# Graph layer and mixture of experts on one core: table, first weights and last x made earlier, late table cut in nine, routing in one slot, end by halves

## The chip, the core and the metric

The kernel runs on one core of a Trainium2 chip. The metric is the time of one execution on the device in microseconds (us); the median of three executions of the kernel before is 581.52 us (580.76 to 582.16). TensorE, VectorE, ScalarE and GpSimd each run their own queue of instructions in order; SyncE issues most of the DMAs, GpSimd the indirect ones (scatters by row number).

## What is computed

6250 nodes with 256 features, 100000 edges, a small graph layer and then a feed-forward layer with 8 experts, of which each node uses 2:

```python
deg = jnp.zeros((num_nodes,)).at[col].add(1.0)
feats = jnp.concatenate([f_deg, f_bet, f_clo, f_eig], axis=-1)   # four functions of deg, 64 wide each
x = x + jax.nn.relu(feats @ W1 + b1) @ W2 + b2                   # graph layer
xn = layernorm(layernorm(x)) * gamma + beta
top_vals, top_idx = jax.lax.top_k(xn @ Wr + br, 2)
w = jax.nn.softmax(top_vals, axis=-1)
h = jax.nn.gelu(xn @ W1[e] + b1[e], approximate=False)           # per expert e, hidden 512
x = x + sum over the two experts of (h @ W2[e] + b2[e]) * w
```

## The kernel before

The order of everything is written out by hand, one block per engine, with semaphores (`S[...]`) between them.

**Counting and features** (to 88 us). VectorE and TensorE count the degrees; VectorE makes the features in three bf16 parts and SyncE writes them to `feat_dram` in one DMA, loads x of group 1 and then reads features back per group (`load_features`). TensorE runs 150 warming matmuls (`keep_warm`, results unused) meanwhile, and VectorE makes `w2l`, the low part of the second weights.

**Graph stage** (88 to 205 us). 49 tiles of 128 nodes, in seven groups of seven (`GROUP`). All four engines walk through numbered slots, `for slot in range(LAST_SLOT + 1)`, one new tile a slot. TensorE in a slot: `hidden` of the new tile, `gnn_out` of the one before, two transposes (`turn_u`) and `logits` for a group that is 10 to 15 slots old, and in slot 7g + `PLACE_SLOT` `places(g)`, eight matmuls over `both` that count how many rows each expert already has. VectorE in a slot: add the tile to x (L968) and its statistics (L970); in slots 7g + 7 and 7g + 8 `norm` and `refine`; in slots 16, 17, 18 and 19 of the group the routing, `route_first` (L842), `route_second` (L848), `route_mask` (L855, writes `both`) and `route_places` (L864, writes the row numbers `dest`). ScalarE does relu, the second normalization and copies out of PSUM. GpSimd scatters each group's normalized rows to `routed`, two scatters a tile (L518), as soon as `dest` is there.

x lies in a ring of five groups (`RINGS`); x of groups 5 and 6 is loaded when group 0 and group 1 have been scattered (`sent[0]`, `sent[1]`). In slot 54, behind `route_places(5)`, VectorE makes the early table (`table_counts`, `table_sums`, `table_rows`): from the counts of the first four groups it fixes the first 20 of the 56 slots of the next stage (expert, row, and which send must be over first). TensorE fills the slots after the last tile with warming matmuls.

**Expert stage** (from 205 us). 56 slots of 256 rows of one expert each. `layer1(s)` is 24 matmuls of 256 columns, `layer2(s)` 24 more; in TensorE's queue stand `layer1(s)`, `turn_x(s+1)`, `layer2(s-1)`. float32 precision is made of two parts each of weights and data: ScalarE copies the high part of the expert's first weights (`high_weights`, two slots ahead), VectorE subtracts for the low part (`low_weights`, one slot ahead), and splits x (`split_x`, L1017 and L1019) and h (`split_h`, L1028 and L1030) likewise. `layer1(s)` waits for `split_x(s)`, `layer2(s)` for `split_h(s)`. VectorE adds the bias (`bias_y`, L1047), ScalarE scales by the routing weight (`scale_y`, L662), GpSimd adds the rows to `out` with indirect DMAs (`send_y`, L545), two a slot. Before slot 0 TensorE runs 12 and 60 warming matmuls.

The other 36 slots come from the late table. VectorE makes it in two blocks: `late_counts` and `late_sums` ahead of slot 0's step, `late_rows` behind slot 1's. GpSimd scatters three tiles of group 5 (`BETWEEN`) and then alternates `send_y` with the tiles that are left. SyncE loads the slots' rows (`load_slot`), the first two once the early table and the scatters of four groups are done.

## Time and profile before

| | us |
|---|---|
| median of three executions (lowest, highest) | 581.52 (580.76, 582.16) |
| the profiled execution, its own time | 579.6 |
| its span, first to last instruction | 577.7 |
| TensorE busy in the span | 518.0 (90%) |
| VectorE busy | 465.8 (81%) |
| ScalarE busy | 394.7 (68%) |
| GpSimd busy | 319.0 (55%) |

The share of busy time says little by itself, since the stages have different limits. The stages are told apart by looking at stretches (busy time of each engine and TensorE's granted clock, as a share of full speed), and within a stretch by the instructions in order of time with the idle time ahead of each and what ended it. PE is TensorE, DVE VectorE, ACT ScalarE, POOL GpSimd.

### The profile page before, as it was taken

The numbers are of one execution on the slowest core, as the hardware profiler recorded it, in microseconds if no ns is written. First come the engines' busy times: TensorE is split into PE (matmuls) and PEld (weight loads), VectorE is DVE, ScalarE is ACT, GpSimd is POOL, SyncE is SP. The second block draws the span as 40 slices with busy tenths as digits, with TensorE's granted clock in tenths as the row PEclk, the third lists the DMA queues.
The fourth block names the chain that finished last, engine by engine and source line by source line (L and its number), as shares of the span: only waits on it lengthen the run. The fifth ranks groups of instructions, "written<-read, shape, count | busy, mean of one in ns | idle before, by whom it ended". The sixth has DMA issues, their size and how long they took to land.

```text
span 577.7 us, 16081 instructions
## 1 busy us (share of the span) xinstructions
PE 518.0 (90%) x4773; PEld 488.8 (85%) x4774; DVE 465.8 (81%) x1205; ACT 394.7 (68%) x912; POOL 319.0 (55%) x304
## 2 busy tenths in 40 slices
PE   1779879999979986899999999999999999999990
PEld 1659875777767986899999999999999999999990
DVE  5999997677757878888888888888887887888860
ACT  3999602665645565587887887887877878878850
POOL 5000010047777771788888687545956645655565
PEclk9999889999997999799999999999999999999996
DMA  3930038358984482476565566543654553445534
GB/s 68 276 116 2 2 86 260 106 149 268 314 273 159 133 272 69 99 169 131 123 119 94 97 104 89 86 73 64 109 83 73 91 82 83 72 76 94 88 42 51
DMA packets 58190, 68.50 MB, mean 119 GB/s; under 512 B 12963, under 2 KB 44909, under 8 KB 58014
## 3 DMA queue, kind: packets, MB, share of 16 engines
q0 software_dynamic: 20736, 27.13, 26.9%
q1 hardware_dynamic: 37406, 40.78, 24.8%
q8 instruction: 24, 0.39, 0.3%
q14 instruction: 24, 0.20, 0.1%
HBM read 31.52 MB, written 36.34 MB: 117 GB/s over the span
## 4 chain that ended last, share of the span: by engine, by line
PE 61%; DVE 19%; issue 6%; POOL 5%; DMA 5%; ACT 1%; DVEq 1%; POOLq 0%; ACTq 0%; SPq 0%
PE bank L1257 9%; PE bank L1258 9%; PE bank L1259 9%; PE bank L1274 8%; PE bank L1275 8%; PE bank L1273 8%; DVE arena L732 6%; POOL routed L518 5%; PE bank L1244 4%; PE bank L1177 3%; DVE arena L736 2%; DMA arena<-in_x_dram 2%; DMA routed<-arena,dest 1%; DVE xtl L1019 1%; DMA arena<-in_dst_dram 1%
## 5 line engine op out<-in xcount | busy, mean ns | idle before, releaser
L545 POOL DMA_INDIRECT out_dram<-arena,y_row x108 | 185.9, 1721 | 31.1 <-issue 28.5
L649 ACT ACTIVATE hbuf<-bank,b1cur 128x256 f32<-128x256 f32 (+1 forms) x224 | 97.7, 463 | 71.8 <-PE bank L1259 67.7
L518 POOL DMA_INDIRECT routed<-arena,dest x98 | 101.2, 1033 | 75.3 <-DVE dest L870 45.7
L1257 PE MATMUL bank<-xth,w1cur 128*128 128x256 f32 (+1 forms) x448 | 128.7, 287 | 9.5 <-DVE xtl L1019 9.4
L1273 PE MATMUL bank<-w2h,hth 128*128 x432 | 125.8, 291 | 1.8 <-DVE htl L1030 1.8
L1259 PE MATMUL bank<-xth,w1cur 128*128 128x256 f32 (+1 forms) x448 | 127.2, 284 | 0.0
L1258 PE MATMUL bank<-xtl,w1cur 128*128 128x256 f32 (+1 forms) x448 | 127.1, 284 | 0.0
L1274 PE MATMUL bank<-w2l,hth 128*128 x432 | 121.3, 281 | 0.0
L1275 PE MATMUL bank<-w2h,htl 128*128 x432 | 121.3, 281 | 0.0
L1257 PEld LDWEIGHTS bank<-xth,w1cur 128*128 128x128 f32 x448 | 86.4, 193 | 12.1 <-DVE xtl L1019 5.7
L1258 PEld LDWEIGHTS bank<-xtl,w1cur 128*128 128x128 f32 x448 | 86.6, 193 | 0.0
L1259 PEld LDWEIGHTS bank<-xth,w1cur 128*128 128x128 f32 x448 | 86.5, 193 | 0.0
L1273 PEld LDWEIGHTS bank<-w2h,hth 128*128 128x128 f32 x432 | 81.5, 189 | 2.0 <-issue 2.0
L1274 PEld LDWEIGHTS bank<-w2l,hth 128*128 128x128 f32 x432 | 81.6, 189 | 0.0
L1275 PEld LDWEIGHTS bank<-w2h,htl 128*128 128x128 f32 x432 | 81.3, 188 | 0.0
L1030 DVE TENSOR_TENSOR htl<-hbuf,hth 128x512 fp32r<-128x512 f32 (+1 forms) x112 | 75.4, 673 | 6.7 <-ACT hth L657 3.7
L529 POOL TENSOR_TENSOR fence<-fence 128x1 f32<-128x1 f32 x56 | 26.9, 480 | 82.0 <-DMA out_dram<-arena,y_row 57.0
L1010 DVE TENSOR_TENSOR w1cur<-w1r,w1cur 128x1024 fp32r<-128x1024 f32 x56 | 68.8, 1229 | 0.0
L643 ACT CAST w1cur<-w1r 128x1024 fp32r x56 | 58.3, 1043 | 4.0 <-DVE slot_row L954 3.5
L630 ACT ACTIVATE arena<-bank,gb 128x256 f32<-128x256 f32 (+1 forms) x112 | 56.2, 553 | 0.4
L1177 PE MATMUL bank<-arena 128*128 128x256 f32 x196 | 52.3, 390 | 0.0
L662 ACT ACTIVATE arena<-arena,weight 128x256 f32<-128x256 f32 x108 | 49.2, 508 | 4.0 <-DVE arena L1047 4.0
(212 smaller groups left out, 910.8 us busy)
## 6 DMA issues: line engine op xcount, KB each, us to landing
xg<-routed SPq DMA_DIRECT2D x52, 259.0 KB, 2.9
arena<-in_x_dram SPq DMA_DIRECT2D x6, 896.0 KB, 7.3
w2l<-in_L_ffn_W_dram SPq DMA_DIRECT2D x1, 4096.0 KB, 19.0
w1r<-in_L_ffn_W_dram SPq DMA_DIRECT2D x8, 512.0 KB, 5.3
out_dram<-arena SPq DMA_DIRECT2D x7, 512.0 KB, 4.8
routed<-pad_rows SPq DMA_DIRECT2D x9, 259.0 KB, 3.8
out_dram<-arena SPq DMA_DIRECT2D x6, 384.0 KB, 3.0
out_dram<-arena,y_row POOLq DMA_INDIRECT x108
```

The costliest lines, as they stand in the source:

```text
L518: pool.indirect_dma_start(out=routed[:, :], out_offset=bass.IndirectOffsetOnAxis(dest[0:rows, g % RINGS, k, j:j + 1], 0), in_=ring[g % RIN ...
L545: pool.indirect_dma_start(out=out[:, :], out_offset=bass.IndirectOffsetOnAxis(y_row[:, row, h:h + 1], 0), in_=ybuf[:, q, h, :], in_offset= ...
L649: act.activation(hbuf[:, b, m, 0:n], bank[2 + 2 * b + m // 2][:, (m % 2) * TILE:(m % 2) * TILE + n], ACT.Gelu, bias=b1cur[:, b, m:m + 1]). ...
L1010: dve.tensor_tensor(w1cur[:, b, 1, :], w1r[:, bass.ds(e * EW, EW)], w1cur[:, b, 0, :].bitcast(F32), ALU.subtract).then_inc(S["wcur_low"], 1)
L1030: dve.tensor_tensor(htl[:, b, m, 0:n], hbuf[:, b, m, 0:n], hth[:, b, m, 0:n].bitcast(F32), ALU.subtract).then_inc(S["htl_ready"], 1)
L1177: mm = pe.matmul(o, g_t[:, t % 2, k, :], w2g[:, k, :], start=False, stop=(k == KD - 1))
L1257: pe.matmul(o, w1cur[:, b, 0, cols], xth[:, b, k, 0:n], start=(k == 0), stop=False)
L1258: pe.matmul(o, w1cur[:, b, 0, cols], xtl[:, b, k, 0:n], start=False, stop=False)
L1259: mm = pe.matmul(o, w1cur[:, b, 1, cols], xth[:, b, k, 0:n], start=False, stop=(k == KD - 1))
L1273: pe.matmul(o, hth[:, b, k, tok], high, start=(k == 0), stop=False)
L1274: pe.matmul(o, hth[:, b, k, tok], low, start=False, stop=False)
L1275: mm = pe.matmul(o, htl[:, b, k, tok], high, start=False, stop=(k == KH - 1))
```

## The change

`last_x` is a new place for x of group 6, in `hbuf`, which the graph stage doesn't use; SyncE loads it in its third round, and VectorE waits for `sent[1]` itself before it writes group 6 into the ring. The features of group 0 (14 of 98 rows) are written and read back first, ahead of the rest and of x of group 1. The routing's three parts stand in slot 16 of a group and `places` in slot 17, so `LAST_SLOT` falls from 61 to 59. The early table is made in slots 39, 40 and 41, with its scratch space in `xg`. The first two slots' weights are made in slots 51 to 54 by ScalarE and VectorE. The late table's steps stand one each behind the expert steps 4 to 12. GpSimd scatters all of group 5 before the first send. In the last two slots `layer2` writes its halves into different PSUM banks, and bias, scaling and sending go by halves; ScalarE scales slots 52 and 53 one step earlier, ahead of the gelus. `low_weights` waits for `h_ps` in place of `h_ready`, which VectorE has already waited for.

```diff
-PLACE_SLOT = 19
+PLACE_SLOT = 17
-BETWEEN = 3
+BETWEEN = 7
...
+        last_x = hbuf[:, :, :, :].rearrange("p b k n -> p (b k n)")[:, 0:GROUP * D].rearrange("p (j d) -> p j d", d=D)
...
-            sp.dma_start(feat_dram.rearrange("r (h l) -> h r l", l=LO),
-                         fparts[:, :, :, :].rearrange("p q f l -> p (q f) l")).then_inc(S["feat_kept"], 16)
-            load_x(1)
+            sp.dma_start(kept[0:first], parts[0:first]).then_inc(S["feat_kept"], 16)
             sp.wait_ge(S["feat_kept"], 16)
             sp.wait_ge(S["bias_moved"], 48)
             load_features(0)
+            sp.dma_start(kept[first:HI], parts[first:HI]).then_inc(S["feat_kept"], 16)
+            load_x(1)
+            sp.wait_ge(S["feat_kept"], 32)
             load_features(1)
...
-                if g >= 3 and g + 2 < GROUPS:
-                    sp.wait_ge(sent[g - 3], 32 * GROUP)
-                    load_x(g + 2)
+                if g == 2:
+                    sp.wait_ge(S["consts"], 1)
+                    load_x(GROUPS - 1)
+                if g == 3:
+                    sp.wait_ge(sent[0], 32 * GROUP)
+                    load_x(RINGS)
...
             for slot in range(LAST_SLOT):
+                if slot == TILES + 2:
+                    act.wait_ge(S["early_table"], 1)
+                    act.wait_ge(S["w1_in"], 16 * E)
+                if slot in (TILES + 2, TILES + 4):
+                    s = (slot - TILES - 2) // 2
+                    e = act.value_load(slot_ei[0:1, s:s + 1], min_val=0, max_val=E - 1)
+                    high_weights(s, s, e)
...
                 b, n = q % 2, rows_at(q, late)
+                if to_come <= 2:
+                    scale_y(s - 2, (q - 2) % 4)
                 gelu(s, b, 0, n)
...
-            scale_y(SLOT_TILES - 2, 2)
-            scale_y(SLOT_TILES - 1, 3)
+            for q in (2, 3):
+                for h in range(2):
+                    act.wait_ge(S["yb_half"], 2 * (q - 2) + h + 1)
+                    act.activation(ybuf[:, q, h, :], ybuf[:, q, h, :], ACT.Copy, scale=weight[:, q, h:h + 1]).then_inc(S["y_ready"], 1)
...
-            ROUTING = ((ROUTE_SLOT, route_first), (ROUTE_SLOT + 1, route_second), (ROUTE_SLOT + 2, route_mask),
-                       (PLACE_SLOT, route_places))
+            TABLE_SLOT = GROUP * (EARLY_GROUPS - 1) + PLACE_SLOT + 1
...
                     if j == 0:
                         dve.wait_ge(x_in[g % RINGS], 16 if g < RINGS else 32 if g + 1 < GROUPS else 48)
+                        if g == GROUPS - 1:
+                            dve.wait_ge(sent[g % RINGS], 32 * GROUP)
...
-                    for at, part in ROUTING:
-                        if slot == GROUP * g + at:
-                            part(g)
-                    if g == EARLY_GROUPS - 1 and slot == GROUP * g + PLACE_SLOT:
-                        dve.wait_ge(S["dest_ready"], EARLY_GROUPS)
-                        then(dve.tensor_copy(early_fill[:], fill[:]))
-                    if g == GROUPS - 2 and slot == GROUP * g + PLACE_SLOT:
-                        table_counts(early_fill)
-                        table_sums()
-                        table_rows(0, EARLY)
+                    if slot == GROUP * g + ROUTE_SLOT:
+                        route_first(g)
+                        route_second(g)
+                        route_mask(g)
+                    if slot == GROUP * g + PLACE_SLOT:
+                        route_places(g)
+                if slot == TABLE_SLOT:
+                    dve.wait_ge(S["dest_ready"], EARLY_GROUPS)
+                    then(dve.tensor_copy(early_fill[:], fill[:]))
+                    table_counts(early_fill)
+                    table_sums()
+                if slot == TABLE_SLOT + 1:
+                    table_experts()
+                if slot == TABLE_SLOT + 2:
+                    table_rows()
+                if slot in (TILES + 3, TILES + 5):
+                    ...
+                    low_weights(s, s, e)
...
-            late_counts()
-            late_sums()
             for q in (0, 1):
                 expert_step(q, q, 16 * ((q + 1) // 2 + 1), experts, 0)
-            late_rows()
...
+                    if s in (4, 5):
+                        late_counts(s - 4)
+                    if s == 6:
+                        late_differences()
+                    if s == 7:
+                        late_sums()
+                    if s == 8:
+                        late_base()
+                    if s == 9:
+                        late_compare()
+                    if s == 10:
+                        late_experts()
+                    if s == 11:
+                        before_table(EARLY, SLOT_TILES, same_e)
+                    if s == 12:
+                        late_rows()
...
-                bias_y(SLOT_TILES - 4 + q, q, experts[q], SLOT_TILES // 2 - 1)
+                dve.wait_ge(y_sent[q % 2], 32 * (SLOT_TILES // 2 - 2))
+                for h in range(2):
+                    dve.wait_ge(S["y_ps"], 2 * (SLOT_TILES - 4 + q) + 1 + h)
+                    dve.tensor_tensor(ybuf[:, q, h, :], bank[(2 if h else 6) + q % 2][:, h * D:(h + 1) * D],
+                                      b2_bc[:, bass.ds(experts[q] * D, D)], ALU.add).then_inc(S["yb_half"], 1)
```

Three places show how the order on the engines changes. The first is TensorE's queue around `places` of group 0. Before (L1166 is `hidden`, L1177 the last of `gnn_out`, L1186 `turn_u`, L1195 `logits`, L1204 `places`):

```order
L1177 MATMUL bank<-arena 128x256 x2
L1166 MATMUL bank<-arena 128x128 x2
L1175 MATMUL bank<-arena,three 128x256
L1177 MATMUL bank<-arena 128x256 x2
L1186 MATMUL bank<-ident,arena 128x128 x4
L1166 MATMUL bank<-arena 128x128 x2
L1175 MATMUL bank<-arena,three 128x256
L1177 MATMUL bank<-arena 128x256 x2
L1186 MATMUL bank<-ident,arena 128x128 x4
L1195 MATMUL bank<-wr_g,arena 128x8 x4
L1204 MATMUL bank<-both,below 128x64
L1204 MATMUL bank<-both,ones 128x64 x7
```

Now (L1238 is `hidden`, L1249 the last of `gnn_out`, L1258 `turn_u`, L1276 `places`):

```order
L1249 MATMUL bank<-arena 128x256 x2
L1276 MATMUL bank<-both,below 128x64
L1276 MATMUL bank<-both,ones 128x64 x7
L1238 MATMUL bank<-arena 128x128 x2
L1247 MATMUL bank<-arena,three 128x256
L1249 MATMUL bank<-arena 128x256 x2
L1258 MATMUL bank<-ident,arena 128x128 x4
```

`places` has moved ahead of two tiles' matmuls, two transposed pairs and one pair of logits. The second place is VectorE's queue in the same slots. Before, one tile's addition (L968) and statistics stand between the routing's parts, and `both` (L855) is written behind the second of them:

```order
L838 TENSOR_TENSOR oh<-rev,r 128x56
L968 TENSOR_TENSOR arena<-arena,bank 128x256
L970 BN_STATS stats<-arena 128x6
L848 SCALAR_TENSOR_TENSOR lg<-oh,lg 128x56
L834 TENSOR_REDUCE m<-lg 128x7
...
L838 TENSOR_TENSOR oh<-rev,r 128x56
L968 TENSOR_TENSOR arena<-arena,bank 128x256
L970 BN_STATS stats<-arena 128x6
L855 TENSOR_TENSOR both<-oh 128x56
```

Now (L1024 is the addition, L871 the one-hot, L881 the start of the second choice, L888 the mask, L897 the start of `route_places`):

```order
L871 TENSOR_TENSOR oh<-rev,r 128x56
L881 SCALAR_TENSOR_TENSOR lg<-oh,lg 128x56
...
L871 TENSOR_TENSOR oh<-rev,r 128x56
L888 TENSOR_TENSOR both<-oh 128x56
...
L1024 TENSOR_TENSOR arena<-arena,bank 128x256
L1026 BN_STATS stats<-arena 128x6
L897 TENSOR_TENSOR posE<-bank,fill 128x56
```

No tile stands between the parts any more, and one between mask and places instead of one behind each part. The third place is VectorE's queue between the last routing and slot 0 of the expert stage. Before (L870 writes the last `dest`, L1073 loads the expert's number, L1010 makes the low weights, L999 starts the routing weights):

```order
L870 TENSOR_REDUCE dest<-oh 128x7
L990 CAST pad_at<-fill 128x8
L1073 TENSOR_LOAD slot_ei
L1073 ISA x2
L1008 ISA
L1008 COPY b1cur<-b1t 128x4
L1010 ISA
L1010 TENSOR_TENSOR w1cur<-w1r,w1cur 128x1024
L999 SCALAR_TENSOR_TENSOR lead<-xg,slot_e 128x2
```

Now (L903, L1059, L1068 and L1071 answer to L870, L990, L999 and L1002):

```order
L903 TENSOR_REDUCE dest<-oh 128x7
L1059 CAST pad_at<-fill 128x8
L1068 SCALAR_TENSOR_TENSOR lead<-xg,slot_e 128x2
L1071 SCALAR_TENSOR_TENSOR lead<-lead,xg 128x2
```

The weights of slot 0 have left this place; they stand with those of slot 1 ahead of the last routing.

## Rows read from the trace of the kernel before

**Rows 1.** Busy time by stretch: length, then busy (instructions) per engine, clock, DMA.

```profile
core 0: us, PE busy (x) PEld busy (x) DVE busy (x) ACT busy (x) POOL busy (x), PEclk, DMA share, GB/s
...
134.30:148.45 14.15, 13.76 (x102) 11.15 (x100) 10.92 (x51) 8.51 (x22) 10.74 (x12) 1.00 0.84 266
...
162.62:182.12 19.50, 16.05 (x102) 12.48 (x100) 11.85 (x53) 8.46 (x22) 14.86 (x16) 0.82 0.63 208
210.08:241.30 31.22, 24.27 (x185) 23.48 (x182) 26.34 (x75) 19.27 (x40) 14.22 (x14) 0.89 0.43 124
244.32:294.00 49.68, 49.68 (x422) 49.59 (x420) 42.87 (x97) 40.11 (x90) 42.26 (x35) 1.00 0.67 139
```

**Rows 2.** Order of time, TensorE, group 0: start, length, instruction, idle before.

```profile
114.89 0.28 PE L1166 MATMUL bank<-arena 30*128 30x128 bf16 x2
...
119.65 0.20 PE L1204 MATMUL bank<-both,below 128*128 128x64 bf16 x1 [0.40 <-DVE both L855]
```

**Rows 3.** Order of time, VectorE and TensorE at the start of group 6.

```profile
173.55 0.42 DVE L968 TENSOR_TENSOR arena<-arena,bank 128x256 f32<-128x256 f32 x1 [5.24 <-DMA arena<-in_x_dram]
...
174.12 0.37 PE L1175 MATMUL bank<-arena,three 128*128 128x256 bf16 x1 [3.45 <-DVE arena L968]
```

**Rows 4.** Order of time, VectorE, first and last part of group 0's routing.

```profile
114.84 0.20 DVE L842 TENSOR_TENSOR lg<-bank,br_bc 128x56 f32<-128x56 f32 x1
...
119.39 0.20 DVE L855 TENSOR_TENSOR both<-oh 128x56 bf16<-128x56 f32 x1
```

**Rows 5.** Order of time, VectorE and TensorE after the last tile.

```profile
188.92 0.21 DVE L842 TENSOR_TENSOR lg<-bank,br_bc 128x56 f32<-128x56 f32 x1
...
190.34 0.60 PE L1186 MATMUL bank<-ident,arena 128*128 128x128 f32 x4
...
191.96 0.27 DVE L855 TENSOR_TENSOR both<-oh 128x56 bf16<-128x56 f32 x1
...
194.22 0.16 DVE L876 TENSOR_TENSOR jump<-early_fill,regions 128x8 f32<-128x8 f32 x1
...
197.03 0.56 PE L1195 MATMUL bank<-wr_g,arena 128*128 128x8 f32 x4
...
199.11 0.21 DVE L842 TENSOR_TENSOR lg<-bank,br_bc 128x56 f32<-128x56 f32 x1
```

**Rows 6.** Order of time, TensorE at the start of the expert stage.

```profile
204.94 0.63 PE L1244 MATMUL bank<-ident,xg 128*128 128x128 f32 x4 [1.72 <-DMA xg<-routed]
...
206.76 3.51 PE L1211 MATMUL bank<-three 128*128 128x128 bf16 x60
210.08 0.36 PE L1257 MATMUL bank<-xth,w1cur 128*128 128x256 f32 x1
...
218.49 0.38 PE L1273 MATMUL bank<-w2h,hth 128*128 x1 [1.77 <-DVE htl L1030]
...
233.19 0.58 PE L1257 MATMUL bank<-xth,w1cur 128*128 128x256 f32 x1 [4.59 <-DVE xtl L1019]
```

**Rows 7.** Order of time, VectorE: starts of the late table's blocks, and what follows.

```profile
213.01 0.16 DVE L893 TENSOR_TENSOR jump<-fill,regions 128x8 f32<-128x8 f32 x1
...
216.59 0.69 DVE L1030 TENSOR_TENSOR htl<-hbuf,hth 128x512 fp32r<-128x512 f32 x1
...
223.25 0.76 DVE L926 TENSOR_TENSOR arena<-arena 128x576 f32<-128x576 f32 x1
```

**Rows 8.** Order of time, TensorE ahead of the graph stage.

```profile
77.29 10.00 PE L1211 MATMUL bank<-three 128*128 128x128 bf16 x150 [4.08 <-DMA arena<-arena]
88.00 0.38 PE L1166 MATMUL bank<-arena 30*128 30x128 bf16 x4 [0.70 <-DMA arena<-feat_dram]
```

**Rows 9.** Waits of VectorE, 244 to 294 us: sum, times, longest.

```profile
DVE xth L1017 <- ACT arena L630: 4.3, 8, 0.6
```

**Rows 10.** Order of time, GpSimd: first send, and the last four tiles' sends.

```profile
231.44 0.68 POOL L529 TENSOR_TENSOR fence<-fence 128x1 f32<-128x1 f32 x1 [12.05 <-ACT arena L662]
...
555.00 0.40 POOL L529 TENSOR_TENSOR fence<-fence 128x1 f32<-128x1 f32 x1 [1.67 <-ACT arena L662]
...
570.17 1.55 POOL L545 DMA_INDIRECT out_dram<-arena,y_row  x1 [0.31 <-issue]
```

More of the change, by code:

```diff
@@ L676, in expert_step @@
                     tanh(s + 1, 1 - b)
-                if later(s, 2):
+                if to_come > 2 and later(s, 2):
                     scale_y(s - 2, (q - 2) % 4, rows_at(q - 2, late))
@@ L1268, in layer2 @@
                     o = bank[6 + b][:, h * D:(h + 1) * D]
+                    if halves and h:
+                        o = bank[2 + b][:, h * D:(h + 1) * D]
                     tok = slice(h * P, (h + 1) * P)
@@ L1283, in expert_step @@
                 if later(s, 1):
-                    layer2(s - 1, 1 - b, rows_at(q - 1, late))
+                    layer2(s - 1, 1 - b, rows_at(q - 1, late), halves=last)
             pe.wait_ge(S["dest_ready"], GROUPS)
```

133 lines of the change are left out of this document (76 added, 57 removed).

## The prediction

> **What bounds the kernel now.** I read the busy time by stretch first, then the order of time of TensorE and VectorE, then the waits. The run has three stages that matter here: the graph stage (49 node tiles in seven groups, up to about 205 us), the start of the expert stage, and its steady part. In the graph stage a group takes 14.15 us, of which TensorE is busy 13.76 and VectorE 10.92 [rows 1]: TensorE sets the pace, and its one wait in each group is 0.40 us, in front of the `places` matmuls, until VectorE has written `both` [rows 2]. One group is different: 19.50 us, 0.82 of the full clock [rows 1]. There VectorE waits 5.24 us for the x of the last group, TensorE waits 3.45 us behind it, and then its matmuls run at the lower of the two clocks (1.2 instead of 2.4 GHz) [rows 3]. The expert stage starts badly: from the first `layer1` at 210.08 to the fifth at 241.30 there are 31.22 us with TensorE at 0.89 of its clock [rows 1, 6], with waits of 1.77 and 4.59 us while VectorE makes the late table [rows 6, 7]. Afterwards TensorE is never idle (49.68 of 49.68 us) and VectorE is busy for 42.87 of them [rows 1]. So whatever adds to TensorE's waits in the graph stage counts in full, and so does whatever the start of the expert stage loses.
>
> **Routing in one slot.** This is the term that decides the sign. `places` of a group moves from slot 19 to slot 17 of its group, on TensorE's queue nine rows earlier, and the three routing parts of VectorE all move into slot 16. Before, in group 0, the routing began at 114.84 and `both` was written at 119.39, with two tiles' work in between; TensorE had two more tiles to do meanwhile and met `places` at 119.65 after 0.40 us of waiting [rows 2, 4]. After the change TensorE meets `places` at the end of slot 17's work, where 114.89 stands now [rows 2]. VectorE's routing without tiles in between takes 191.96 - 188.92 = 3.04 us [rows 5]; from 114.84 that gives 117.88, and the way to TensorE costs 119.65 - 119.39 = 0.26 [rows 2, 4], so 118.14. TensorE waits 3.25 us where it waited 0.40: 2.85 more, in five groups whose `places` stand among tiles. TensorE has 14.15 - 13.76 = 0.39 us a group to spare, and that is the very wait already counted, so nothing absorbs it: 5 x 2.85 = **+14.2**. VectorE gains slack by it, GpSimd sees its rows earlier only in group 0.
>
> In the trace TensorE's queue stood still for 0.40 us in front of `places` although the next tile's matmuls needed nothing from it [rows 2]. The Trainium skill (TensorE: Matmul & The Clock Gate, section on LDWEIGHTS and MATMUL as separate instructions) says that matmuls stay in program order and only weight loads are pulled ahead. By that rule the wait can't be filled with the next tile; if matmuls could pass, the term would be near nothing (rival 3).
>
> **What the longer waits do to the clock.** The trace has TensorE idle for 1.77 and 1.72 us with the next matmul at its usual length, and for 3.45 and 4.59 us with a slow one after it (0.58 us for the form that takes 0.36) [rows 3, 6]. 3.25 lies between and much nearer to 3.45, which was followed by 5.35 - 3.45 = 1.90 us of loss beyond the idle time (19.50 - 14.15 for the stretch) [rows 1, 3]. Bounds for five waits: nothing, and 5 x 1.90 = 9.5. I take half, **+4.7**: the 3.45 us wait is one example only, and both ends of this gap are open.
>
> The same page of the skill, in its section on HAM oscillation, says that a kernel whose TensorE waits once in every pass of its loop can lose the clock in every pass, so that the price is paid per pass and not once. By that rule the term is the upper end, 9.5 (rival 2); this trace, with one such wait, can't tell.
>
> **x of the last group early.** It lands in `hbuf` long before its use, and VectorE then waits only for `sent[1]`, which the 3.45 us were not waiting for last. The stretch falls back to an ordinary one: 19.50 - 14.15 = **-5.3** [rows 1].
>
> **Early features.** The first group's rows of `feat_dram` go first, and x of group 1 no longer stands between. But TensorE's 150 warming matmuls run from 77.29 to 87.29, and the first `hidden` starts at 88.00 after 0.70 us of waiting [rows 8]. More than that can't be had: **-0.7**.
>
> **Early table and tail.** The table costs VectorE 199.11 - 194.22 = 4.89 us [rows 5]. It moves into slots 39 to 41, where VectorE has 14.15 - 10.92 = 3.2 us a group idle [rows 1] and 2.85 more by TensorE's new wait: hidden, 0 (up to 1.7 if those waits were not there). In the tail, `places` of group 5 now stands ahead of the last group's transposes: it can't run before 191.96 + 0.26 = 192.22, and with its own matmuls (an estimate of 0.3) and ten warming ones (a sixth of 3.51, 0.6) the first transpose comes at about 193.1 instead of 190.34 [rows 2, 5, 6]. That is +2.75. Against it stands that VectorE is free when the last logits end: before, they ended about 197.5 and the routing began at 199.11 because of the table [rows 5]: -1.6. Tail: **+1.1**. The weights made in these slots are two copies and two subtractions, some 4 us of VectorE before the last logits and after `places` of group 5; covered.
>
> **Start of the expert stage.** TensorE waited 1.72 us for the first routed rows [rows 6]. They depend on GpSimd, whose scatters end at the same time or earlier, and on the early table, which is made sooner, while the last routing comes later. So they are there by then, and an estimated 0.6 of the 1.72 goes (VectorE's last step after `places` takes the rest). First weights ahead: **0**, because 60 warming matmuls stand between 206.76 and 210.08 in front of `layer1` [rows 6], and the rows are split by then with or without; without that cover it would be worth 1.4, VectorE's weight step of 1.2 and a load of the expert number. Then the late table's two blocks (216.59 - 213.01 = 3.58, and from 223.25 to about 228.3, 5.1) go from the path [rows 7]. An ordinary slot takes 6.2 us (eight in 49.68, TensorE never idle) [rows 1]; one `layer1` (half a slot, 3.1) and three slots make 21.7 against the 31.22 now, the lost clock included: -9.5. Together **-10.1**.
>
> **The nine pieces.** The same 8.7 us of VectorE come back behind slots 4 to 12. Cut where the diff cuts, the two blocks [rows 7] give 0.83, 0.78, 0.41, 0.86, 0.70, 1.58, 1.22, 1.01 and 1.28. The slot's VectorE waits 4.3 us in 8 slots for ScalarE, 0.53 each [rows 9], and is not busy for 6.8 us, 0.84 each [rows 1]. What of each piece exceeds 0.53 makes 4.0, what exceeds 0.84 makes 1.8. **+3.0**; bounds 1.8 and 8.7, no gain, since nothing is taken away here.
>
> **The end by halves.** The last instructions are GpSimd's: it starts four sends of two scatters at 555.00 and issues the last at 570.17, 1.9 us apart without a pause worth the name [rows 10]. Halving bias and scaling ahead of that queue buys nothing; scaling two tiles earlier can bring the first of these sends forward by up to 1.4. But the same two scalings now stand ahead of the last gelus, up to +0.6 for TensorE, and GpSimd's queue covers it. **-0.7** (-1.4 to +0.6).
>
> GpSimd now sends all of group 5 before its first `out` scatter (7 instead of 3 tiles). It idles 12.05 us there now [rows 10], so nothing is late: 0.
>
> Sum: 14.2 + 4.7 - 5.3 - 0.7 + 1.1 - 10.1 + 3.0 - 0.7 = **+6.2**. On the profiled execution's 579.6 us this gives 585.8; the median of the three runs is 581.52, 1.9 above it, so **587.7**.
>
> **Rivals.** (1) *The clock holds* through waits of 3.25 us: without the 4.7, 583.0. For it: no wait below 3.45 in the trace lost the clock. Against: 3.25 is close to it. Chance 0.22. (2) *The clock falls at each of the five waits*: 4.8 more, 592.5. For it: it did so at every wait of 3.45 and more. Chance 0.18. (3) *The waits cost TensorE nothing*, because the graph stage isn't paced by it: without 14.2 and 4.7 the last routing would come 5 us sooner than now, at about 199, and the sum would be 568.8, or a few us more where the first routed rows, here by 204.94 now [rows 6], hold it up: 570, faster. It decides from the point where the five waits cost less than 12.7 altogether, 2.5 each, clock included, which is close to the 2.85 that I count: that makes the sign less sure than the size of the terms. For it: VectorE's 3.2 idle us a group. Against: 13.76 of 14.15. Chance 0.12. (4) *The early x doesn't come early or GpSimd becomes the bound*: the first routed rows need four groups of its scatters and were there at 204.94 [rows 6]; the scatters begin no later than now, and the last routing, by the terms above, ends 9 to 14 us after the 204.3 it ends at now. I give it nothing of its own.
>
> **How the numbers follow.** Forecast (half of the falls) 0.48, rivals 0.22, 0.18, 0.12. A measurement tells 0.2% from no change, 1.2 us. Rival 3 is faster; of rival 1, with 583.0 and unknowns of 3 us, a third is within 1.2 us, and a quarter faster. Faster 0.17, same 0.10, slower 0.73. The range for 8 in 10 leaves out rival 3 and a little above rival 2: low from rival 1 with the pieces and the end at their good ends (-1.2 and -0.7) 581.1, high from rival 2 with a little of the pieces' bad end, 593.5.
>
> **What would show it.** A wait of about 3.2 us in front of `places` in each of groups 0 to 4, and groups of 17 us or more instead of 14.15; stretches of lower clock after some of them; the last routing done near 213 to 218 instead of 204.3; then a first `layer1` 5 us later, and no waits over 1 us between the first five; `layer1` of slots 9 to 13 with short waits for `xtl`; the last scatter about as far behind TensorE's last matmul as now. I am wrong if groups stay near 14 us, or if the pieces hold TensorE up by more than 5 us.

## The result, and the profile after

The changed kernel takes 592.43 us (median of four executions, 591.61 to 593.95); the kernel before 581.14 (579.25 to 582.16) beside it. The ratio is 1.0201, with a 95% interval of 1.0165 to 1.0237: 11.3 us slower. The prediction was 587.7 (581.1 to 593.5), so the sign and the range held, and the size was 4.7 short. The profiled execution of the changed kernel is one of 591.61 us with a span of 589.7; that of before had 577.7, so 11.9 us have to be found (589.66 less 577.74).

Line numbers of the changed kernel: `places` L1276, `gnn_out` L1247 and L1249, transposes of the graph stage L1258, warming L1283, tile add L1024, `both` L888, `turn_x` L1316, `layer1` L1329, bias add L1107, `xtl` L1079, pieces of the late table L927 to L981.

Busy time by stretch of the changed kernel, same columns as [rows 1]: four graph groups, each from `places` to `places`, then the expert stage from the first `layer1`.

```profile
core 0: us, PE busy (x) PEld busy (x) DVE busy (x) ACT busy (x) POOL busy (x), PEclk, DMA share, GB/s
...
117.86:136.35 18.49, 15.31 (x99) 12.12 (x99) 11.28 (x52) 8.73 (x22) 12.66 (x13) 0.90 0.52 172
136.35:154.62 18.27, 15.16 (x99) 12.12 (x99) 11.22 (x52) 8.54 (x22) 13.46 (x15) 0.91 0.78 255
154.62:171.58 16.96, 13.74 (x100) 11.15 (x100) 11.34 (x52) 8.51 (x22) 12.54 (x14) 0.96 0.86 283
171.58:190.96 19.38, 16.19 (x99) 12.72 (x100) 15.78 (x78) 8.69 (x22) 14.73 (x16) 0.85 0.50 175
...
226.60:245.00 18.40, 18.40 (x159) 18.40 (x157) 14.65 (x32) 14.51 (x31) 4.67 (x6) 1.00 0.35 99
245.00:319.72 74.72, 69.52 (x572) 67.90 (x570) 65.48 (x166) 54.44 (x121) 60.59 (x48) 1.00 0.63 121
319.72:369.40 49.68, 49.68 (x422) 49.68 (x421) 41.82 (x97) 40.26 (x90) 27.41 (x25) 1.00 0.49 83
```

A group took 14.15 us in [rows 1] and takes 16.96 to 19.38 here. The third of the four, 16.96, is the idle time alone (14.15 + 2.8); the others are 1.3 to 2.4 longer still, with the granted clock at 0.85 to 0.91. The start of the expert stage, 0.89 of the clock in [rows 1], is now without idle time at full clock. But from 245.00 to 319.72 TensorE is idle for 5.2 us, where before it was never idle.

TensorE in order of time at group 0's `places`, the counterpart of [rows 2]: start, length, instruction, idle time before it.

```profile
113.71 1.03 PE L1249 MATMUL bank<-arena 128*128 128x256 f32 x4
117.86 0.20 PE L1276 MATMUL bank<-both,below 128*128 128x64 bf16 x1 [3.12 <-DVE both L888]
...
118.53 1.42 PE L1249 MATMUL bank<-arena 128*128 128x256 f32 x4
119.75 1.06 PE L1258 MATMUL bank<-ident,arena 128*128 128x128 f32 x4
...
121.25 1.63 PE L1249 MATMUL bank<-arena 128*128 128x256 f32 x4
122.71 0.60 PE L1258 MATMUL bank<-ident,arena 128*128 128x128 f32 x4
```

The wait is 3.12 us where it was 0.40. Behind it four transposes take 1.06 us instead of 0.60 and four of the wide matmuls up to 1.63 instead of 1.03: TensorE runs at 1.2 GHz, and is back at 2.4 by 122.71.

Waits of TensorE from 88 to 245 us (sum, times, longest), then its order of time at the start of the expert stage and at the first late piece, the counterpart of [rows 6].

```profile
PE bank L1276 <- DVE both L888: 18.2, 6, 3.2
PE bank L1316 <- DVE dest L903: 1.2, 1, 1.2
```

```profile
207.15 0.20 PE L1276 MATMUL bank<-both,below 128*128 128x64 bf16 x1 [2.35 <-DVE both L888]
...
208.10 1.06 PE L1258 MATMUL bank<-ident,arena 128*128 128x128 f32 x4
...
220.12 0.19 PE L1276 MATMUL bank<-both,below 128*128 128x64 bf16 x1
...
221.67 0.66 PE L1316 MATMUL bank<-ident,xg 128*128 128x128 f32 x4 [1.15 <-DVE dest L903]
...
226.60 0.36 PE L1329 MATMUL bank<-xth,w1cur 128*128 128x256 f32 x1
...
261.43 0.38 PE L1329 MATMUL bank<-xth,w1cur 128*128 128x256 f32 x1 [0.95 <-DVE xtl L1079]
```

Five of the six waits for `both` are 3.11 to 3.21 us; the sixth, 2.35, stands ahead of the last transposes and is followed by the lower clock too (1.06 instead of 0.60). The wait for the last group's x [rows 3] is gone. VectorE in order of time behind the first two late pieces:

```profile
255.46 0.22 DVE L930 CAST arena<-ntile_i 128x8 f32<-128x8 int32 x1
256.80 0.69 DVE L1107 TENSOR_TENSOR arena<-bank,arena 128x512 f32<-128x512 f32 x1 [1.12 <-issue]
...
262.91 0.38 DVE L930 CAST arena<-ntile_i 128x8 f32<-128x8 int32 x1
264.20 0.69 DVE L1107 TENSOR_TENSOR arena<-bank,arena 128x512 f32<-128x512 f32 x1 [0.90 <-DMA out_dram<-arena,y_row]
```

A piece is not followed at once by the bias add (L1107): there is a gap of 1.12 and 0.90 us. In the kernel before (where the add is L1047) a step was, for example the one that ended at 248.23:

```profile
248.32 0.69 DVE L1047 TENSOR_TENSOR arena<-bank,arena 128x512 f32<-128x512 f32 x1
```

Where the 11.9 us come from, by the first transposes of each slot: the first `turn_x` comes at 221.67 instead of 204.94 (+16.7); from there to the sixth it takes 29.22 instead of 39.22 us (-10.0); the ten slots from the sixth to the sixteenth take 68.83 instead of 61.64 (+7.2); from there to the last -1.1; from the last to the span's end 25.44 instead of 26.37 (-0.9).

### The profile page after: what moved, and what is told of

Its sections match the earlier page's. It is cut to its first block, busy times and chain, and to the rows that moved or that the text cites. A ratio compares the mean times of both kernels' runs of the same rounds, so it can differ in the third digit from the quotient of the medians.

```text
span 589.7 us, 16037 instructions
## 1 busy us (share of the span) xinstructions
PE 521.8 (88%) x4753; PEld 491.1 (83%) x4754; DVE 466.0 (79%) x1207; ACT 395.1 (67%) x912; POOL 316.9 (54%) x305
## 4 chain that ended last, share of the span: by engine, by line
PE 63%; DVE 16%; issue 7%; DMA 5%; POOL 4%; ACT 1%; POOLq 1%; DVEq 1%; ACTq 0%
PE bank L1329 8%; PE bank L1330 7%; PE bank L1331 7%; PE bank L1249 6%; PE bank L1348 6%; PE bank L1349 6%; PE bank L1347 6%; DVE arena L765 6%; DMA out_dram<-arena,y_row 4%; PE bank L1283 4%; PE bank L1316 3%; PE bank L1267 3%; PE bank L1258 2%; DVE arena L769 2%; POOL out_dram L561 2%
## 5 line engine op out<-in xcount | busy, mean ns | idle before, releaser
L561 POOL DMA_INDIRECT out_dram<-arena,y_row x104 | 181.3, 1743 | 33.5 <-issue 31.3
L534 POOL DMA_INDIRECT routed<-arena,dest x98 | 98.1, 1001 | 75.1 <-DVE dest L903 46.4
L1329 PE MATMUL bank<-xth,w1cur 128*128 128x256 f32 (+1 forms) x448 | 127.9, 285 | 9.9 <-DVE xtl L1079 9.7
L1329 PEld LDWEIGHTS bank<-xth,w1cur 128*128 128x128 f32 x448 | 85.5, 191 | 13.1 <-issue 9.9
L545 POOL TENSOR_TENSOR fence<-fence 128x1 f32<-128x1 f32 x56 | 24.7, 441 | 92.8 <-DMA out_dram<-arena,y_row 74.0
L1249 PE MATMUL bank<-arena 128*128 128x256 f32 x196 | 54.8, 404 | 0.0
L642 ACT ACTIVATE arena<-bank 128x256 f32<-128x256 f32 x49 | 18.9, 388 | 46.8 <-PE bank L1238 46.6
```

The lines of the kernel that those rows point to most:

```text
L534: pool.indirect_dma_start(out=routed[:, :], out_offset=bass.IndirectOffsetOnAxis(dest[0:rows, g % RINGS, k, j:j + 1], 0), in_=ring[g % RIN ...
L561: pool.indirect_dma_start(out=out[:, :], out_offset=bass.IndirectOffsetOnAxis(y_row[:, row, h:h + 1], 0), in_=ybuf[:, q, h, :], in_offset= ...
L1249: mm = pe.matmul(o, g_t[:, t % 2, k, :], w2g[:, k, :], start=False, stop=(k == KD - 1))
L1329: pe.matmul(o, w1cur[:, b, 0, cols], xth[:, b, k, 0:n], start=(k == 0), stop=False)
```

## The experiments

Each run stands beside runs of the kernel before on the same chip. The twelve, e1 to e12, are told in five groups.

**What the routing costs.** Two runs undo it in the changed kernel, in two ways.

```diff
-PLACE_SLOT = 17
+PLACE_SLOT = 19
...
                     if slot == GROUP * g + ROUTE_SLOT:
                         route_first(g)
+                    if slot == GROUP * g + ROUTE_SLOT + 1:
                         route_second(g)
+                    if slot == GROUP * g + ROUTE_SLOT + 2:
                         route_mask(g)
```

> The changed kernel with the three routing parts back in slots 16, 17 and 18 and `places` in slot 19; all other parts of the change stay. Theory (TensorE, in order, waits for `both`, and then runs at the lower clock): the waits in front of `places` fall from 3.1-3.2 us to 0.4 or less, the groups go back from 17.0-19.4 us to 14.2-14.6, and the first transpose of the expert stage, at 221.67 now, comes at 201 to 204 (13.8 us of waits and 5 to 7 us of lower clock are gone). Time 572 to 576 us, below the kernel before. Rival (VectorE's added work in the graph stage, the early table in slots among tiles and the first weights, is what holds the groups up): groups stay at 16 us or more and the time at 586 or more.

Measured (e1): 578.9 us (574.11 to 580.86, ten executions), ratio 0.9967 (0.9933 to 1.0001): not below the kernel before by more than the noise, and above the 572 to 576 expected. The profiled execution is one of 574.28; three of ten were at 574, with a mean granted clock of 0.981 to 0.984, and seven between 577.6 and 580.9, with 0.971 to 0.978; what sets those apart isn't shown. In the trace the first three intervals between `places` are back at 14.16 to 14.31 us with waits of 0.40 to 0.42 for `both`, and the first `turn_x` comes at 205.23, 16.4 us earlier: the routing was the whole loss of the graph stage. It was expected at 201 to 204, but the fourth interval takes 17.51. VectorE and TensorE in order of time at the last group show why (here L1249 is the tile's first matmul):

```profile
174.18 0.18 DVE L1001 CAST slot_row<-xg 128x20 int32<-128x20 f32 x1
174.26 0.41 DVE L1024 TENSOR_TENSOR arena<-hbuf,bank 128x256 f32<-128x256 f32 x1
...
174.82 0.37 PE L1249 MATMUL bank<-arena,three 128*128 128x256 bf16 x1 [2.38 <-DVE arena L1024]
```

x has landed (the add doesn't wait for it), but with `PLACE_SLOT` 19 the early table moves to slots 41 to 43, beside group 5's `norm` and `refine`, and the add stands behind it without a pause.

The other way leaves the routing in one slot and moves only `places` back:

```diff
-PLACE_SLOT = 17
+PLACE_SLOT = 19
```

> The changed kernel with routing still in one slot, but `places` (on TensorE and on VectorE) two slots later, in slot 19. Theory (only the place of `places` on TensorE's queue counts): two tiles' work, 4.4 us in the trace of the kernel before, covers VectorE's 3.04 us of routing, the waits in front of `places` vanish, and the time is within 3 us of the kernel with three slots, 572 to 578. Rival (the bunch of 3.04 us on VectorE holds up the tiles' adds, and TensorE waits for those instead): waits of 1 to 3 us in every group in front of the tiles' matmuls, time 582 to 592.

Measured (e2): the rival came true. The profiled execution took 583.27 us; the four lay between that and 602.24, so no interval is given and only the trace is used. Waits of TensorE, 88 to 300 us:

```profile
PE bank L1247 <- DVE arena L1024: 12.1, 6, 2.4
```

`both` is there in time, but VectorE's 3 us in a row keep the tile adds back, and TensorE waits 1.81 to 2.44 us for those, six times (five behind the routing; the sixth, 2.26, behind the early table as in e1). So the three slots are needed for their own sake: VectorE's routing has to be mixed with the tiles' work.

**What the clock costs.** TensorE is given work in the wait; nothing comes earlier by it.

```diff
             def places(g):
+                if g < GROUPS - 2:
+                    if g:
+                        pe.wait_ge(S["dest_ready"], g)
+                    for n in range(50):
+                        pe.matmul(bank[1][:, P:2 * P], three[:, :], three[:, :], start=True, stop=True)
                 pe.wait_ge(S["mask_ready"], g + 1)
```

> The changed kernel with 50 small matmuls (about 2.9 us at the 0.0585 us that each takes in the warming row) into an unused part of a bank ahead of the wait for `both`, in groups 0 to 4. VectorE's end, and so the time at which `places` can run, isn't touched. Theory (part of the 16.7 us is the lower clock after the waits): the granted clock stays at 1.00 in the groups, the groups last 17.0 us instead of 18.49, 18.27, 16.96 and 19.38, the first transpose of the expert stage comes 5 to 7 us earlier, near 215.5; time 585 to 588. Rival (the groups are longer for another cause than the clock): no change, 591 to 594, or slower by what the matmuls cost.

Measured (e3): 585.52 us (584.51 to 590.2), ratio 1.0101 (1.003 to 1.0171). Busy time by group:

```profile
118.24:135.10 16.86, 16.53 (x149) 14.01 (x149) 11.13 (x52) 8.47 (x22) 11.32 (x12) 1.00 0.60 183
135.10:152.04 16.94, 16.53 (x150) 14.02 (x150) 11.22 (x52) 8.52 (x22) 12.98 (x14) 1.00 0.86 270
152.04:169.23 17.19, 16.53 (x150) 14.01 (x150) 11.53 (x52) 8.59 (x22) 12.92 (x15) 1.00 0.87 291
169.23:186.19 16.96, 16.52 (x150) 14.00 (x150) 15.20 (x78) 8.53 (x22) 13.00 (x14) 1.00 0.50 176
```

Clock 1.00, groups of 17.0, first `turn_x` at 215.47 instead of 221.67. That is 6.2 us earlier, though the graph stage of this run began 0.4 later (first `gnn_out` at 88.91, not 88.53). So the lower clock behind the five waits costs 6.6 us, the idle time the rest.

**What the rest of the graph stage is worth.** The routing alone, in the kernel before (`ROUTE_SLOT` for all three parts), and the changed kernel without its early x:

```diff
-PLACE_SLOT = 19
+PLACE_SLOT = 17
...
-            ROUTING = ((ROUTE_SLOT, route_first), (ROUTE_SLOT + 1, route_second), (ROUTE_SLOT + 2, route_mask),
+            ROUTING = ((ROUTE_SLOT, route_first), (ROUTE_SLOT, route_second), (ROUTE_SLOT, route_mask),
```

> The kernel before with only this edit: the three routing parts in slot 16 and `places` in slot 17. Theory: five waits of about 3.2 us instead of 0.4 (+14), lower clock after most of them (+5 to +7), while the wait of 5.24 us for the last group's x shrinks or goes, since TensorE gets there later (-3 to -5): 593 to 598. Rival (it is the combination with the early table on VectorE that costs): 582 to 588.

Measured (e4): 598.11 us (597.25 to 599.7), ratio 1.0295 (1.025 to 1.0339); waits of TensorE, 88 to 300 us:

```profile
PE bank L1204 <- DVE both L855: 17.9, 6, 3.2
PE bank L1257 <- DVE xtl L1019: 5.2, 3, 4.6
PE bank L1273 <- DVE htl L1030: 1.6, 1, 1.6
```

The five waits alone make the kernel slower than the whole change does, and the wait for the last group's x has gone without any early load.

```diff
-                to = ring[g % RINGS][:, :, 0:D] if g + 1 < GROUPS else last_x
+                to = ring[g % RINGS][:, :, 0:D]
...
-                if g == 2:
-                    sp.wait_ge(S["consts"], 1)
-                    load_x(GROUPS - 1)
-                if g == 3:
-                    sp.wait_ge(sent[0], 32 * GROUP)
-                    load_x(RINGS)
+                if g >= 3 and g + 2 < GROUPS:
+                    sp.wait_ge(sent[g - 3], 32 * GROUP)
+                    load_x(g + 2)
```

> The changed kernel with x of the last group loaded as in the kernel before, into its ring after the scatters. By the prediction's term for the early x the time rises by 5.3 us, to about 597. Theory now: with the longer groups TensorE gets to the last group some 14 us later and the late x has landed by then, so nothing changes: 591 to 594, and no wait in front of the last group's first tile.

Measured (e7): 594.17 us (591.68 to 595.16), ratio 1.0236 (1.0198 to 1.0274); no wait ahead of the last group. The first `turn_x` comes 2.2 us later than in the changed kernel (223.87), and the four intervals between `places` are 2.3 longer in sum (75.4, not 73.1), since here none of the four was free of the lower clock. So the early x is worth nothing here that the trace shows, not 5.3.

**What the pieces cost.** First GpSimd, the other suspect for the slots of 7 us, is given less to do between its sends; then the late table is made in one go.

```diff
-BETWEEN = 7
+BETWEEN = 11
...
-            scatter(GROUPS - 2, 0, BETWEEN)
+            scatter(GROUPS - 2)
+            scatter(GROUPS - 1, 0, BETWEEN - GROUP)
```

> The changed kernel, but GpSimd also sends four of the seven tiles of group 6 before its first `out` scatter (11 tiles instead of 7), in the 12.34 us that it idles there now; only three tiles are left between the sends. Theory P (the nine pieces on VectorE stretch the slots): the 7.2 us that the slots from the sixth to the fifteenth lose stay at 5 us or more. Theory G (GpSimd's queue, 7.0 us a slot with a send and two scatters against 6.15, holds VectorE's bias adds up): the loss falls to 3 us or less, and the time by 4 or more, to 588 or less.

Measured (e5): 593.2 us (591.72 to 594.43), ratio 1.0229 (1.0195 to 1.0263); the ten slots take 68.5 instead of 68.83. GpSimd's queue is not it.

```diff
+            late_counts(0)
+            late_counts(1)
...
+            late_rows()
             leads(0, 0, 16)
...
-                    if s in (4, 5):
-                        late_counts(s - 4)
...
-                    if s == 12:
-                        late_rows()
```

> The changed kernel with the whole late table, about 8.7 us of VectorE, ahead of the expert stage's first work on VectorE instead of in nine pieces; seven tiles of group 6 still stand between the sends. The first `layer1` comes about 9 us later, with some lower clock behind it, so the time rises by 2 to 5 us, to 594 to 598; what counts are the slots from the sixth to the fifteenth. Theory P: they take 6.15 us again, within 1 us in sum. Theory G: they still lose 3 us or more.

Measured (e6): 593.1 us (590.8 to 595.64), ratio 1.0229 (1.0183 to 1.0275). The ten slots by stretch, from the sixth `turn_x` to the sixteenth:

```profile
259.68:321.23 61.55, 61.55 (x523) 61.55 (x521) 53.73 (x121) 49.75 (x111) 53.55 (x40) 1.00 0.63 125
```

They lose nothing. The third `turn_x` comes 8.85 us later behind the second instead (18.45, not 9.60): in one go ahead of everything the table costs all of its 8.7 us, in nine pieces 7.2.

```diff
                     split_x(s + 1, 1 - b, rows_at(q + 1, late))
+                if piece:
+                    piece()
                 split_h(s, b, 1, rows_at(q, late))
```

> The changed kernel with each of the nine pieces of the late table inside its expert step, behind the `xtl` of the next slot and ahead of the second half of the `h` split, instead of behind the step and ahead of the bias add. Theory A (what the prediction left out are the gaps of 0.5 to 1.1 us ahead of the bias add behind five of the pieces, 4.4 us in sum, and they belong to that place): the gaps go, and the slots from the sixth to the fifteenth lose 2 to 4 us instead of 7.2; time 588 to 591. Theory B (the gaps belong to the pieces, wherever they stand, or VectorE has no room at all for them): 6 to 8 us lost, 591 to 594.

Measured (e11): 588.94 us (585.6 to 590.05), ratio 1.0148 (1.0085 to 1.0211); by the times alone that isn't clear of the changed kernel's 1.0201 (1.0165 to 1.0237), so the trace decides. The same stretch, and VectorE in order of time behind the first piece:

```profile
249.91:313.91 64.00, 62.98 (x522) 61.86 (x521) 60.58 (x154) 49.73 (x111) 54.18 (x44) 1.00 0.67 125
```

```profile
253.28 0.17 DVE L930 CAST arena<-ntile_i 128x8 f32<-128x8 int32 x1
...
254.88 0.69 DVE L1107 TENSOR_TENSOR arena<-bank,arena 128x512 f32<-128x512 f32 x1
```

No bias add of these slots has idle time before it any more, and the loss is 64.00 - 61.5 = 2.5 us. The gaps belong to the place between a step's end and the next bias add, not to the pieces. The profile names a send, "issue" or VectorE itself as what ended them; a send can't be it for the first, since slot 3's bias add waits for none. What fills four of the five longer gaps stands in the trace of the changed kernel, in rows of VectorE's queue (DVEq) that don't count as busy: the bias add needs its expert's number, and where no earlier step has left it in a register, the queue loads it first (`value_load`, L1116). These are the four loads (shortest, median and longest in ns, start of the first and last), and then the same four in e11:

```profile
L1116 DVEq TENSOR_LOAD <-slot_ei x4: 301/360/562, 255.7 to 311.5; - x4
```

```profile
L1116 DVEq TENSOR_LOAD <-slot_ei x4: 299/304/311, 254.1 to 305.6; - x4
```

In the changed kernel each load starts only when the piece's last small instruction has started or ended, since the small ones wait for one another, and from its start to the bias add (256.80, 264.20, 304.71, 312.47) pass 0.85 to 1.09 us. In e11 the `h` split's subtraction of 0.69 us stands behind the piece, and the load runs beside it: from 254.06, while VectorE subtracts from 253.95 to 254.64. The fifth gap, 0.51 us ahead of the add at 270.43, has no such load before it and stays open.

**The first weights, and a better kernel.**

```diff
-                if slot in (TILES + 3, TILES + 5):
...
-                    low_weights(s, s, e)
...
+            low_weights(0, 0, e)
             leads(0, 0, 16)
...
+            low_weights(1, 1, e)
             softmax(1, 1, 1)
```

> The changed kernel with the first two slots' weights made after the last routing, as in the kernel before. By the prediction's term (60 warming matmuls cover them) nothing changes: 591 to 594, and the second to third transposes of the expert stage stay 9.60 us apart. Rival, from the run with five edits, where this step was undone too and those two stood 10.74 us apart with TensorE waiting 0.62 us for `xtl` of slot 1: the warming covers slot 0 only, and about 1.1 us are lost there; 592 to 595.

Measured (e9): 594.76 us (594.07 to 595.97), ratio 1.0255 (1.0222 to 1.0288). The second and third `turn_x` are 10.67 us apart instead of 9.60: the weights ahead are worth 1.1 us, for slot 1.

Three kernels put the readings together. They keep the early x, the end by halves and the early start of the expert stage, and have the routing in three slots. The first also moves two parts of the early table to slots 48 and 50, cuts the late table into 13 pieces, makes the first weights late and sets `BETWEEN` to 11:

> The changed kernel with five edits: routing in three slots and `places` in slot 19; the early table's second and third part in slots 48 and 50, since in the run with three slots they stood with group 5's refinement and TensorE waited 2.38 us; 11 tiles sent before the first `out` scatter; the late table in 13 pieces of 0.3 to 0.8 us instead of nine; the first weights after the last routing as in the kernel before. By the theory the first transpose of the expert stage comes at 198 to 202 and the slots up to the fifteenth lose 2 us or less in sum: 564 to 570 us. If the slots still lose 6 us or the graph stage stays at 204, it is 572 to 578.

Measured (e8): 580.97 us (578.19 to 583.3), ratio 1.0015 (0.9995 to 1.0034): neither of the two ranges expected. Its TensorE after the last logits, its GpSimd ahead of the first send, and a wait of its VectorE (200 to 330 us):

```profile
195.81 7.18 PE L1276 MATMUL bank<-three 128*128 128x128 bf16 x90
202.83 0.19 PE L1269 MATMUL bank<-both,below 128*128 128x64 bf16 x1
```

```profile
239.53 0.96 POOL L534 DMA_INDIRECT routed<-arena,dest  x1 [0.30 <-issue]
240.51 0.21 POOL L546 TENSOR_TENSOR fence<-fence 128x1 f32<-128x1 f32 x1
```

```profile
DVE arena L1107 <- DMA out_dram<-arena,y_row: 7.8, 4, 4.7
```

Two covers turned into bounds. The 90 warming matmuls after the last logits take 7.18 us, at a granted clock of 0.70 (5.18 in the kernel before), while VectorE needs about 3.5 for the routing (in the changed kernel 216.40 to 220.0). And GpSimd, which scatters from about 120 us on without a pause, 1.27 us each, is now late with the first send, so that VectorE's bias add once waits 4.7 us for a buffer: with the graph stage 17 us shorter, 11 tiles ahead of the first send are too many. The second kernel mends both:

```diff
-BETWEEN = 11
+BETWEEN = 5
...
                 if slot == LAST_SLOT:
-                    keep_warm(50)
+                    keep_warm(15)
...
+                if slot == TABLE_SLOT + 14:
                     table_experts()
                     table_rows()
...
+            for n in range(3):
+                late_piece(n)
             experts = {}
             for q in (0, 1):
```

> The kernel with five edits, with what its trace showed mended: only five tiles sent before the first `out` scatter, since the scatters of 49 tiles run without a pause from 120 to 245 us and the first send stood behind them; the early table's second and third part in slot 55, where VectorE waits for the last logits; 55 instead of 90 warming matmuls after the last logits, since 90 of them lasted 5.2 to 7.2 us and VectorE needs 3.3; the first three pieces of the late table ahead of the first expert step, where VectorE waits for ScalarE, the other ten behind steps 4 to 13. Expected by the theory: first transpose of the expert stage at 196 to 200, slots up to the fifteenth losing 2 to 4 us, 563 to 570 us. If GpSimd's queue still holds the bias adds up, there is again a slot of 8 us or more and the time is 572 to 580.

Measured (e10): 570.98 us (569.73 to 571.7), ratio 0.9848 (0.982 to 0.9877): faster than both kernels, though a little above what was expected. How much each of the edits gave was not measured apart. The end of its chain ahead of the first `turn_x` (start, length, what), and that instruction:

```profile
192.10 2.44 DMA routed<-arena,dest
...
195.85 4.15 DMA xg<-routed
```

```profile
200.13 1.09 PE L1309 MATMUL bank<-ident,xg 128*128 128x128 f32 x4 [2.84 <-DMA xg<-routed]
```

GpSimd's scatters of four groups now set the start of the expert stage. The last run puts the late pieces inside the steps as well:

> The kernel of 570.98 us with its ten late pieces inside the steps in the same way. By theory A it loses 2 to 3 us in the slots from the sixth to the sixteenth instead of 5.9: 567 to 569 us. By theory B nothing changes: 570 to 572.

Measured (e12): 570.8 us (570.17 to 573.22), ratio 0.9838 (0.9773 to 0.9903): the same time as e10, as theory B had it. By the traces that is two differences that cancel: the first `turn_x` comes 2.4 us earlier (197.74), of it 1.7 because `places` of group 0 already does, which the edit doesn't touch, and from the sixth `turn_x` to the last it takes 2.9 us longer. Eleven slots from the sixth `turn_x` on lose 1.1 us in sum (5.9 in e10), as theory A had it, but then one bias add waits long, and the next `layer1` runs at the lower clock:

```profile
300.98 0.69 DVE L1105 TENSOR_TENSOR arena<-bank,arena 128x512 f32<-128x512 f32 x1 [5.45 <-PE bank L1343]
```

```profile
305.35 0.58 PE L1323 MATMUL bank<-xth,w1cur 128*128 128x256 f32 x1 [4.49 <-DVE xtl L1077]
```

The profile names TensorE, but the matmuls that this add (slot 13's) waits for had ended at 294.73. It writes the buffer that GpSimd's send of slot 9 reads; the two scatters of that send were issued at 292.87 and 295.06, the last of their rows landed at 300.74, and VectorE's wait for them ends at 300.76. So GpSimd's queue is the bound here too.

## Why the prediction was right in sign and short in size

| step | predicted | measured | by |
|---|---|---|---|
| five waits for `both` | +14.2 | +13.8 (15.8 less 5 x 0.40) | trace; e1, e4 |
| lower clock behind them | +4.7 (0 to 9.5) | +6.6 | e3 |
| wait for the last x gone | -5.3 | -5.3, but not by the early x | e4, e7 |
| early features | -0.7 | -0.2 (first `gnn_out` 88.53, was 88.74) | trace |
| tail | +1.1 | about +2.4 (the rest of +17.3 at the last `places`) | trace |
| first routed rows | -0.6 | -0.6 (wait 1.15, was 1.72) | trace |
| start of the expert stage | -9.5 | -10.0, of it -1.1 by the first weights | trace, e9 |
| nine pieces | +3.0 (1.8 to 8.7) | +7.2 | e6, e11 |
| slots after them | 0 | -1.1 | trace |
| end by halves | -0.7 | -0.9 | trace |
| sum | +6.2 | +11.9 | |

*Routing in one slot.* The working held step by step: VectorE's 3.04 us in a row, no work of TensorE to cover it, five waits of 3.1 to 3.2 us against the 3.25 worked out. The Trainium skill (TensorE: Matmul & The Clock Gate, section Step-by-step: what each phase is for) has matmuls in program order; by that rule a wait is filled only by what stands ahead of it in the queue, and the traces agree: in the changed kernel no tile passed `places`, and in e3 the matmuls written ahead of it filled the wait. Rival 3 (the waits cost nothing) is out by e4.

*The clock.* The mechanism was right and half of the falls too few. The intervals of the changed kernel show the price falling in three of the four (1.3, 1.5 and 2.4 us beyond 16.96) and not in one, after waits that differ by 0.1 us; e3 puts the whole, the fifth included, at 6.6. Rival 1 (the clock holds) is out. Rival 2, all five at 1.90, has the number nearest to the result, 592.5, but not for its reason: the clock cost 6.6 and not 9.5, and the pieces made up the difference. The Trainium skill (TensorE: Matmul & The Clock Gate, section HAM oscillation — how this bites in real kernels) says that the price comes back in every pass of a loop whose waits are long enough to lose the clock; here it came back in most, three of the four intervals.

*The tail.* Mis-sized by about 1.3. My 2.75 was the wait in front of the sixth `places` with its own matmuls and ten warming ones, which stood on TensorE's path before as well; what I left out is that the clock falls behind this wait too. The wait measured 2.35, and the lower clock costs some 1.6 more: from 207.40 to 211.84 TensorE takes 4.44 us for work whose parts make 2.81 in the trace of before. The early table's 1.5 come back as I had it. In the trace of before, waits of 1.77 and 1.72 us had cost no clock [rows 6].

*x of the last group early.* The number was right and the cause wrong. The step "it lands long before its use" is true but changes nothing here, since TensorE reaches the last group over 10 us later anyway (its first add is at 184.97, and x had landed at 173.55 [rows 3]): e4 loses the same wait without the edit, and in e7 undoing it brings no wait back. The two terms weren't independent.

*First weights ahead.* "60 warming matmuls cover it" holds for slot 0 only. Slot 1's weights stood ahead of its split on VectorE, with nothing in front of `layer1` to cover them: 1.1 us (e9).

*The nine pieces.* This is the step that failed most. The bounds held, but I took a value near the lower one from the room VectorE has in a slot, 0.53 to 0.84 us [rows 1, 9], and added up only the pieces' own lengths. The changed kernel has some 4.4 us of gaps more, behind the pieces, ahead of the bias add: e11 has the same pieces without the gaps and loses 2.5, as the room says. Of the 4.4, 3.4 are the four gaps with a register load, which ran beside a longer instruction before and has nothing to run beside behind a piece. Of the waits for `xtl` that I named for `layer1` of slots 9 to 13, three came (slots 11 to 13, 0.56 to 1.13 us); slots 9 and 10 had none, and slots 6, 7 and 14 had one each that I hadn't named. I had written that more than 5 us here would make me wrong.

*The end by halves.* Right by its working: GpSimd's last six scatters take 9.5 us from the first start to the last in both kernels, so halving bought nothing, and they start 1.3 us sooner behind the last `turn_x`. TensorE's last matmul comes 1.3 later, twice the 0.6 I allowed, and GpSimd's queue covers it. One sign that I had named misses by this: the last scatter starts 4.2 us behind the last matmul, and 6.8 before.

*The last routing* is done at 221.6, outside the 213 to 218 that I gave as a sign: the graph stage came out 3.3 us above my terms, most of it the clock (1.9) and the tail (1.3).

*GpSimd.* Its zero held in this kernel: e5 changes its queue and not the time. "I give it nothing of its own" held only as long as the graph stage is slow: in e8, e10 and e12 it is the next bound, once the routing's 16 us are gone.

## What to carry over

A step moved forward on an in-order engine has to be costed against the engine that feeds it: what stood between the two was cover, and the price of a wait is its length and the clock behind it, here 13.8 and 6.6 us, more than all gains of the change together. Two terms that meet at the same wait don't add: ask of each what it is worth when the other has been made. Work for an engine's idle time is sized by the room in one pass, and then its place in the pass is tried, since the same nine pieces cost 7.2 us behind the step and 2.5 inside it. There the load of a register ran beside a subtraction of 0.69 us and cost nothing; behind the short instructions of a piece it left VectorE idle for 0.7 to 1.1 us.

## What the runs showed that I had not expected

The granted clock fell behind a wait of 2.35 us (transposes of 1.06 instead of 0.60 us) and, in the third of the four intervals, cost nothing measurable behind one of 3.11; in the trace of before 1.72 and 1.77 us had been free. Counted over the changed kernel and the six others with these waits (e4, e5, e6, e7, e9, e11), of 28 intervals between the `places` of groups 0 to 4 three cost nothing (16.93 to 16.96 us, behind waits of 3.11, 3.14 and 3.22), and 25 took 18.2 to 19.5. The length of the wait alone doesn't tell which.

VectorE had gaps of 0.5 to 1.1 us ahead of the bias add behind five of the nine pieces, and none with the pieces elsewhere in the step. Four of them are a load of 0.3 to 0.6 us into a register and the queue's steps behind it, which VectorE's busy time doesn't count.
